# Cross attention and an expert FFN on one core: moving the residual addition to the front of slot 3

**Profiler page.** The page is one execution under the profiler, slowest core; times in us unless marked ns, Lnnn a source line. Parts: engine busy times, 40 slices in busy tenths (PEclk is TensorE's granted clock), DMA queues, the critical chain, the costliest instruction groups (busy, mean ns, idle before and its releaser), DMA issues.

```text
span 1148.8 us, 38445 instructions
## 1 busy us (share of the span) xinstructions
PE 1102.1 (96%) x15914; PEld 905.2 (79%) x15914; DVE 1043.4 (91%) x4057; ACT 713.2 (62%) x1241; POOL 22.2 (2%) x25
## 2 busy tenths in 40 slices
PE   6789799999999999999999999999999999998998
PEld 5664688878788888878788887878888887877887
DVE  3979999999999999999999999999999999999833
ACT  2478666666666656666666666566566666664653
POOL 6000000000000000000000000000000000000000
PEclk9899999999999999999999999999999999999999
DMA  9300000000010000101000000001000000000000
GB/s 332 131 10 12 11 12 1 30 3 29 3 29 3 20 12 2 30 3 29 3 20 12 2 30 3 29 3 29 3 20 12 3 20 3 11 3 11 3 10 11
DMA packets 18462, 26.96 MB, mean 23 GB/s; under 512 B 1008, under 2 KB 17264, under 8 KB 17264
## 3 DMA queue, kind: packets, MB, share of 16 engines
q1 hardware_dynamic: 18288, 24.51, 6.5%
HBM read 20.32 MB, written 4.19 MB: 21 GB/s over the span
## 4 chain that ended last, share of the span: by engine, by line
DVE 71%; PE 16%; issue 11%; ACT 2%; DVEq 0%; DMA 0%; SPq 0%; ACTq 0%
DVE hot_a L831 11%; DVE bank L852 11%; DVE top_at L730 8%; DVE w_lo L860 6%; DVE top L732 5%; PE bank L1096 4%; DVE hot_j L760 3%; DVE hot_j L835 3%; PE bank L1077 3%; DVE best L752 2%; DVE stats L678 2%; DVE hot_a L775 2%; PE bank L1079 1%; DVE normed L603 1%; DVE hot_a L787 1%
## 5 line engine op out<-in xcount | busy, mean ns | idle before, releaser
L1096 PE MATMUL bank<-z,down_t 128*128 128x256 f16 x3072 | 379.5, 274 | 1.0 <-ACT w_lo L462 0.5
L1077 PE MATMUL bank<-up,w_hi 128*128 128x256 f16 x2048 | 349.8, 273 | 12.6 <-DVEq L882 12.6
L1096 PEld LDWEIGHTS bank<-z,down_t 128*128 128x128 f16 x3072 | 297.1, 98 | 49.9 <-ACT w_lo L462 0.7
L1079 PE MATMUL bank<-up,w_lo 128*128 128x256 f16 x1024 | 279.5, 273 | 0.0
L471 ACT ACTIVATE bank<-bank,gelu_scale 128x512 f32<-128x512 f32 x256 | 170.0, 664 | 157.3 <-PE bank L1096 153.6
L1077 PEld LDWEIGHTS bank<-up,w_hi 128*128 128x128 f16 x2048 | 198.3, 98 | 49.2 <-issue 18.0
L455 ACT ACTIVATE w_hi<-bank 128x512 f16<-128x512 f32 x256 | 153.0, 598 | 132.5 <-DVE bank L852 132.4
L508 ACT ACTIVATE s_all<-bank,s_scale 128x512 f32<-128x512 f32 x256 | 161.6, 685 | 51.3 <-PE bank L1120 51.2
L852 DVE TENSOR_TENSOR bank<-bank,s_all 128x512 f32<-128x512 f32 x256 | 177.3, 693 | 10.9 <-ACT bank L471 5.0
L831 DVE TENSOR_TENSOR hot_a<-codes_t,col 128x2048 f16<-128x2048 f16 x128 | 155.4, 1214 | 2.0 <-PE bank L1120 1.6
L860 DVE TENSOR_TENSOR w_lo<-bank,w_hi 128x512 f16<-128x512 f32 x160 | 109.2, 682 | 33.3 <-ACT w_hi L455 30.5
(11 more groups left out here) (137 smaller groups left out, 1070.2 us busy)
## 6 DMA issues: line engine op xcount, KB each, us to landing
x_in<-in_x SPq DMA_DIRECT2D x16, 256.0 KB, 2.8
q_t<-in_ctx SPq DMA_DIRECT2D x16, 256.0 KB, 3.0
s_all<-in_L_ffn_expert_down SPq DMA_DIRECT2D x4, 1024.0 KB, 11.4
s_all<-in_L_ffn_expert_up SPq DMA_DIRECT2D x4, 1024.0 KB, 13.4
out_dram<-x SPq DMA_DIRECT2D x16, 256.0 KB, 2.2
up<-in_L_ffn_w_q SPq DMA_DIRECT2D x1, 2048.0 KB, 12.6
up<-in_L_ffn_keys SPq DMA_DIRECT2D x2, 256.0 KB, 13.3
up<-in_L_xattn_w_q SPq DMA_DIRECT2D x1, 256.0 KB, 2.7
```

The costliest lines, as they stand in the source:

```text
L1077: mm(acc[t], w_hi[:, (n - UP_LAG) % WBUF, e, cols], up[:, 2 * j + e, part, :], start=(j == 0 and e == 0 and t == 0 and part == 0), stop=Fa ...
L1079: u = mm(acc[t], w_lo[:, (n - UP_LAG) % WBUF, e, cols], up[:, 2 * j + e, 0, :], start=False, stop=last, skip_group_check=True)
L1096: h = mm(h_ps[n % HBUF][:, e * NTOK : (e + 1) * NTOK], down_t[:, gp, a, j * P : (j + 1) * P], z16[:, (it + 1) % 3, zp, a, :], start=(e == ...
```

**Timings so far.**

| what | value |
|---|---|
| time, median of 3 runs | 1152.61 us (1150.71 to 1157.48) |
| profiled execution: time, span | 1150.8 us, 1148.8 us |
| TensorE matmul busy | 1102.1 us, 96% |
| VectorE busy | 1043.4 us, 91% |
| ScalarE busy | 713.2 us, 62% |
| chain that ended last | VectorE 71%, TensorE 16%, issue 11%, ScalarE 2% |
| one batch, 525.1 to 590.9 us | TensorE 65.13, VectorE 63.45, ScalarE 42.11 us busy of 65.80 |
| one batch, 590.9 to 656.6 us | TensorE 64.86, VectorE 63.14, ScalarE 41.98 us busy of 65.70 |
| last stretch, 1102.0 to 1148.8 us | TensorE 42.09, VectorE 17.53, ScalarE 19.95 us busy of 46.80 |

**Reference program.**

```python
x = x + xattn(layernorm(x), ctx)
xn = rmsnorm(layernorm(x)) * norm_w
q = (xn @ w_q.T).reshape(b, t, H, 2, DK)
s1, i1 = top_k(q[..., 0, :] . keys[:, :, 0, :], 8); s2, i2 = the same with half 1
fs, pk = top_k(s1[..., :, None] + s2[..., None, :], 8)     # the 8 best of 64 sums
fi = (i1 * 64 + i2) at pk                                   # expert numbers, 0 to 4095
hidden = gelu(xn . expert_down[fi]) * relu(fs)
out = x + sum_k hidden_k * expert_up[fi_k]
```

**Change tried.** In slot 3 VectorE's addition of the finished batch to its tokens is placed ahead of the low half and of the multiplication by the weights; before, it came behind both. In the other slots nothing is different.

```diff
                 for k in range(SLOTS):
-                    if lagged(stages, k, LOW_LAG) and k not in LOW_LEFT:
-                        low_part((it - 2) * NPAIR + k - LOW_LAG)
-                    if lagged(stages, k, 1):
-                        times_weight(it, k)
                     if "tail" in stages and k == 3:
 
                         dve.wait_ge(up_done, (it - 2) * NPAIR)
...
                         fin.met()
                         dve.sem_inc(out_ready, 1)
+                    if lagged(stages, k, LOW_LAG) and k not in LOW_LEFT:
+                        low_part((it - 2) * NPAIR + k - LOW_LAG)
+                    if lagged(stages, k, 1):
+                        times_weight(it, k)
                     if "pick" in stages:
```

**After the run.** Run time stayed within half a per cent, down by 0.37%.

| | before | after |
|---|---|---|
| median of 14 runs each | 1151.57 us | 1147.91 us |
| ratio after to before | | 0.9963, 95% interval 0.9949 to 0.9976 |
| profiled execution: time, span | 1150.8, 1148.8 us | 1147.93, 1145.9 us |

The change makes the kernel faster by 0.37% (0.24% to 0.51%), 4.3 us by the ratio and 3.7 us by the medians. First the page of the profile after: the chain that ended last, then two groups of TensorE's matmuls, each with its busy time in us, the mean ns of one, and the idle time before the group with the releaser that ended most of it.

A forecast was written before the change was run, and what follows sets the result against it. VectorE was taken to bound the kernel for most of the span, with TensorE carrying the chain at the end. Zero from the full batches, 2.4 us from the last two and a possible 1.7 us from the clock gave 1150.0 us, range 1146.6 to 1153.0.

The forecast's parts named there:

- The last two batches bring 2.4 us: a shift of 1.2 us and a wait of 1.2 us that goes: Last two batches: TensorE's 4.11 us wait is cut by about 1.2 us, its 1.17 us wait goes wholly; together 2.4 us.
- The thirteen full batches bring nothing: Full batches: VectorE does the same work in the same time, so TensorE loses its saved 0.54 us again; priced at zero.
- one later result of VectorE: Full batch: the place where TensorE would lose again the 0.54 us it no longer waits for the finished batch.
- VectorE never waits for TensorE: Full batch: claimed that VectorE has no wait for TensorE, so an earlier TensorE gains nothing there; priced at zero.
- If the shorter wait leaves the clock up, up to 1.7 us more; a chance of a third: Matmuls after TensorE's waits in the last two batches: a clock staying up returns up to 1.7 us more; chance a third.
- The wait until the additions have drained makes the kernel slower, 1154 us: Drain ahead of the low half: VectorE loses 0.2 us in 14 batches, 2.8 us, and stretches; slower by over 0.5% 0.04.
- the sure part: Last two batches: 2.4 us from the shift and the vanished wait, without the possible clock gain.

**Why the prediction was right, and which term it mis-sized.**

The main cause of the 4.3 us is that TensorE carries the chain in the last two batches with dense work, which have no attention beside it, and that TensorE there waited for VectorE's additions. With the additions first in these two alone the kernel took 0.9968 of the time of before (3.7 us less). With them first only in the thirteen full batches, which have attention, picks and dense work at once, it took 1.0002.

*The last two batches bring 2.4 us: a shift of 1.2 us and a wait of 1.2 us that goes.* Right. The traces show TensorE's wait of 4.11 us in the first of the two cut to 2.92, and that of 1.17 us in the second gone. With the additions first in the first of the two alone the kernel was 1.8 us faster (0.6 to 3.1); in the second alone 1.8 us as well (0.0 to 3.7, so just at the edge of no gain). Trace against trace, 2.47 us went between the additions of the thirteenth full batch and the last ones.

*The thirteen full batches bring nothing.* This is the term that was mis-sized, though the timed runs can't tell its size from nothing. By the traces it is 0.8 us: the twelve distances between the additions of successive full batches sum to 788.43 us before and 787.40 after, and 0.22 us of that is lost again between the thirteenth full batch and the last two. The same 787.4 appears when only the full batches are changed, and 788.3 in all three kernels where they keep the old order. TensorE's wait of 0.54 us in each did come back, in the batch looked at as three waits of 0.2 us; the prediction had one later result of VectorE, and two of the three are for ScalarE. But *VectorE never waits for TensorE* was too strong. VectorE's products with the weights in slots 5 and 6 run back to back (one row, x2), and the second needs a gelu of ScalarE that needs TensorE's matmuls. In the kernel before they took

```profile
535.17 1.40 DVE L852 TENSOR_TENSOR bank<-bank,s_all 128x512 f32<-128x512 f32 x2
535.18 0.66 ACT L471 ACTIVATE bank<-bank,gelu_scale 128x512 f32<-128x512 f32 x1 [1.00 <-PE bank L1096]
```

and after

```profile
600.92 0.66 ACT L471 ACTIVATE bank<-bank,gelu_scale 128x512 f32<-128x512 f32 x1 [0.71 <-PE bank L1096]
601.26 1.29 DVE L852 TENSOR_TENSOR bank<-bank,s_all 128x512 f32<-128x512 f32 x2
```

In both the gelu (L471) waited for TensorE's matmuls (L1096). Before, it began with the pair and ended at 535.84 us, in the middle of it; after, it began 0.34 us ahead of the pair. So VectorE lost about 0.1 us there to a TensorE that came late. The pair took 1.39 or 1.40 us in twelve of the thirteen full batches of every trace with the old order, and 1.29 in all thirteen with the new. The wait behind the additions takes some of it back, and most batches go from 65.66 to 65.61 us.

About half of the 1.03 us by which the twelve distances shrank comes from two batches, which took about 65.9 us in every trace with the old order and 65.6 with the new. In the trace of before VectorE stood 0.26 us in front of the attention's addition in the first of them, and 0.52 us behind the additions in the second:

```profile
602.56 0.88 DVE L911 SCALAR_TENSOR_TENSOR x<-bank,inv_sum,x_in 128x256 f32<-128x256 f32 x2 [0.26 <-DVE inv_sum L907]
661.05 1.22 DVE L787 TENSOR_TENSOR hot_a<-hot_a,top_at 128x2048 f16<-128x2048 f16 x1 [0.52 <-DVE x L879]
```

The new order has one such longer stop too, behind the additions of the thirteenth full batch, where the loss of 0.22 us lies: 0.56 us in place of 0.21.

```profile
988.08 0.69 DVE L860 TENSOR_TENSOR w_lo<-bank,w_hi 128x512 f16<-128x512 f32 x1 [0.56 <-DVE x L875]
```

What held VectorE at these places no run shows.

*If the shorter wait leaves the clock up, up to 1.7 us more; a chance of a third.* In the trace after, it did not stay up. After the wait of 2.92 us the granted clock was at the lower level at once (0.50 from 1051.39 to 1053.39 us); the twelve matmuls of the next product with `expert_down` took 1.56 us in place of 2.14, and the whole batch gained 0.33 us beyond the waits. How much of this the shorter wait brought is open, as the batch differed by 0.2 us also where the wait of 4.11 us stayed. The two durations that the prediction compared for this term, 2.14 and 1.31 us, differ by 0.83 us only; 1.7 comes out when the whole stretch of before at a lowered clock is taken (0.80, 0.50 and 0.84 in three windows of 2 us). As a bound on the gain it was too high in the one trace where the clock stayed up. With the additions first in the first of the last two batches alone, the clock stayed at 1.00 after a wait of 2.92 us. TensorE then came early to its transposition of the encoded picks and waited 0.92 us for VectorE, and the stretch from this batch's additions to the next gave 0.58 us beyond the cut wait. The Trainium skill ("TensorE: Matmul & The Clock Gate", Part 1: The HAM clock gate) says that the clock follows how busy the array has been of late, with 1.2 GHz as the idle level. The traces in which the clock fell agree, with a granted clock of 0.50 after the wait; the one in which it stayed at 1.00 after the same 2.92 us shows that the length of the wait alone did not settle it here.

*The wait until the additions have drained makes the kernel slower, 1154 us.* It did not happen. The wait is there (0.21 us ahead of the low half in most batches, 3.6 us over fifteen batches, where the prediction counted fourteen), and the full batches are shorter all the same. Nor did VectorE's additions stretch: their median is 475 ns in both traces.

The sum by the traces is 1.03 - 0.22 = 0.81 us from the full batches, 1.19 and 1.17 us from the two waits and 0.33 us at the first of these: 3.50 us, against 2.4 forecast as the sure part and 2.6 with the rest. Measured were 1147.91 us against 1150.0 forecast; 1.0 us of this difference is no part of the change, as the forecast started from 1152.61 us, the median of three runs, and the median of 14 is 1151.57. The 4.3 us of the ratio lie above the 3.5 of the traces, but its interval (2.8 to 5.9 us) holds them; the profiled execution of before, at 1150.8 us, was also 0.8 us below the median of the 14 runs.

**What to carry to other kernels.**

In this kernel a wait was worth its length only where its engine carried the chain to the end: TensorE's fifteen waits for one signal summed to 12.6 us, and the two in the last two batches, where VectorE has less to do, brought most of the gain. "Sometimes, kernels have multiple regimes, where the most-contended engine changes over time", as the Trainium skill has it ("Perfetto Trace Analysis", Optimization Strategy); here VectorE paces the full batches and TensorE the last two, so price a change in each stage by itself. When startup differs by several microseconds from execution to execution, compare the distances between the same instruction of successive batches: apart from the two longer batches they agreed within 0.04 us in each trace here, and show effects of 0.05 us that the timed runs can't.

**What the hardware showed that was not expected.**

After waits of one length TensorE's clock did not behave alike. Three traces have a wait of 2.91 to 2.92 us. With the additions first in every batch the clock was at its lower level from the first matmuls on. With them first in the last two batches it fell about 1.1 us after the matmuls had begun again. With them first in the first of these two it did not fall at all. After the wait of 4.11 us it fell in all three traces that have it, some 0.5 to 0.8 us after the matmuls had begun again, not while TensorE stood idle. What the first of the last two batches gained with the shortened wait beyond the waits themselves varied from 0.2 to 0.6 us, and one trace with the full wait of 4.11 us differed from the kernel before by 0.2 us as well.
